# Graph convolution: the last node group's products, scalings and Relu on its 53 real columns in place of 128

**Trace summary.** One profiled execution on the slowest core, in us unless ns is written; L12 is line 12 of the kernel. 1 busy time (PEld: TensorE's weight loads), 2 busy tenths in 40 slices (PEclk: granted clock), 3 DMA queues, 4 the chain that ended last, 5 costly groups with the idle time before them and its releaser, 6 DMA issues. The chain is left out here.

```text
span 2327.2 us, 45208 instructions
## 1 busy us (share of the span) xinstructions
PE 1864.8 (80%) x11073; PEld 1408.3 (61%) x11073; DVE 1171.6 (50%) x3551; ACT 731.6 (31%) x1391; POOL 1399.0 (60%) x1436
## 2 busy tenths in 40 slices
PE   3665679999958888888886898888885888888986
PEld 3333334444436777666664676767773677777765
DVE  7999976535243444444442344444443344444443
ACT  6667644434341222222221122222221111111111
POOL 1333334433037777777755777777774777777774
PEclk8889889999968888888885878898787777777777
DMA  2000034442034555555534545545552444555442
GB/s 61 0 0 0 0 82 110 118 119 66 1 113 125 125 133 130 128 132 127 126 88 112 127 124 131 135 127 126 129 133 78 123 119 124 127 127 128 123 125 69
DMA packets 231861, 236.79 MB, mean 102 GB/s; under 512 B 77378, under 2 KB 198668, under 8 KB 231796
## 3 DMA queue, kind: packets, MB, share of 16 engines
q1 hardware_dynamic: 191860, 154.12, 24.9%
q0 software_dynamic: 39936, 81.87, 15.4%
HBM read 201.32 MB, written 34.51 MB: 101 GB/s over the span
## 5 line engine op out<-in xcount | busy, mean ns | idle before, releaser
L1690 POOL DMA_INDIRECT shared<-src_table,idx x1248 | 1187.0, 951 | 442.7 <-issue 379.9
L1739 ACT ACTIVATE shared<-bank,b_col 128x512 f32<-128x512 f32 x312 | 214.3, 687 | 877.1 <-PE bank L1834 873.9
L1834 PE MATMUL bank<-ident,shared 128*128 128x128 f32 x1248 | 286.8, 324 | 202.9 <-DMA shared<-src_table,idx 201.5
L1843 PE MATMUL bank<-w,shared 128*128 128x128 f32 x2496 | 429.8, 328 | 2.6 <-ACT shared L1739 2.6
L1853 PEld LDWEIGHTS bank<-shared 128*128 128x128 f32 x2496 | 396.6, 241 | 30.3 <-issue 17.6
L1853 PE MATMUL bank<-shared 128*128 128x39 f32 x2496 | 390.0, 317 | 20.8 <-DVE shared L1543 13.7
L1834 PEld LDWEIGHTS bank<-ident,shared 128*128 128x128 f32 x1248 | 192.0, 162 | 351.9 <-DMA shared<-src_table,idx 275.9
L1843 PEld LDWEIGHTS bank<-w,shared 128*128 128x128 f32 x2496 | 391.6, 239 | 3.4 <-issue 3.4
L1543 DVE TENSOR_TENSOR shared<-bank,b_neg 128x512 f32<-128x512 f32 x312 | 215.2, 690 | 236.0 <-PE bank L1843 234.2
L1827 PE MATMUL bank<-shared,w1c_pair 96*128 96x512 bf16 x624 | 223.8, 445 | 39.1 <-DMA shared<-edge_table 39.1
L1507 DVE COPY idx<-src_sb 128x4 int32 (+1 forms) x312 | 60.7, 195 | 370.4 <-PE bank L1834 356.8
(11 more groups left out here) (216 smaller groups left out, 1988.8 us busy)
## 6 DMA issues: line engine op xcount, KB each, us to landing
shared<-edge_table SPq DMA_DIRECT2D x312, 192.0 KB
shared<-dst_short SPq DMA_DIRECT2D x312, 117.0 KB
shared<-src_table,idx POOLq DMA_INDIRECT x1248
edge_table<-x_nm SPq DMA_DIRECT2D x104, 128.0 KB, 2.4
shared<-dst_table SPq DMA_DIRECT2D x312, 29.2 KB
x_nm<-in_edge_q SPq DMA_DIRECT2D x13, 512.0 KB, 3.6
edge_table<-x_nm SPq DMA_DIRECT2D x104, 64.0 KB, 1.8
dst_table<-shared SPq DMA_DIRECT2D x47, 96.0 KB
```

The lines of the kernel that those rows point to most:

```text
L1690: pool.indirect_dma_start(out=rows[:, j, :], out_offset=None, in_=src_old, in_offset=bass.IndirectOffsetOnAxis(ap=idx[:, j:j + 1].bitcast( ...
L1739: act.activation(r1[:, k % 2, :], z[k % 2][:, :], ACT.Relu, bias=b1_col[:, 0:1]).then_inc(relu1_done, 1)
L1834: ins = pe.matmul(z[k % 2][:, t * P:(t + 1) * P], rows[:, k * TPC + t, :], ident[:, :], start=False, stop=(t == TPC - 1), is_transpose=True)
L1843: ins = pe.matmul(y[k % 2][:, t * P:(t + 1) * P], r1[:, k % 2, t * P:(t + 1) * P], w2[:, :], start=True, stop=True)
```

**Starting point.**

- median of 3 runs: 2334.12 us (2327.57 to 2339.54)
- profiled execution: 2328.86 us, span 2327.2 us
- TensorE busy over the span: 1864.8 us (80%), weight loads 1408.3 us (61%)
- VectorE / ScalarE / GpSimd busy: 1171.6 / 731.6 / 1399.0 us
- the products of the layers (L1091): 1575 matmuls, first start 309.7 us, last 639.2 us
- of these with 512 / 128 columns: 1350 / 225
- a 512-column evacuation (L1255): 0.68 us

**Computes.**

```python
h = jnp.maximum(_layernorm(x, axis=-1), 0.0)
x = x + _L0_gnn_ref(h, edge_index, W1, b1, W2, b2, W3, b3)

def gcn_layer(x, W, b, src, dst, num_nodes):
    h = x @ W
    deg = jnp.zeros((num_nodes,)).at[dst].add(1.0) + 1.0
    dinv = jax.lax.rsqrt(deg)
    coef = dinv[src] * dinv[dst]
    msg = h[src] * coef[:, None]
    agg = jnp.zeros_like(h).at[dst].add(msg)
    agg = agg + h * (dinv * dinv)[:, None]
    return agg + b

x1 = relu(gcn_layer(x, W1, b1, ...)); x2 = relu(gcn_layer(x1, W2, b2, ...)); out = gcn_layer(x2, W3, b3, ...)
```

**Modification.** Two helpers give the real columns of a group; for the first six groups they are all 512, for the last 53. The products, the evacuation, the Relu and the second scaling take them in place of the group's whole width. The columns from 3125 to 3199 of `h_fm` are then no longer written in these layers.

```diff
+            def real(n):
+                b, nb = GROUPS[n]
+                return min(nb * P, N - b * P)
+
+            def real_cols(n):
+                b = GROUPS[n][0]
+                return slice(b * P, b * P + real(n))
...
                 def product(l, s, part, m):
-                    g, ng = GROUPS[m]
-                    return pe.matmul(bank[m][:, 0:ng * P], parts[:, s, part, :], count_bufs[(l * BLOCKS + s) % 3][:, cols(g, ng)],
+                    return pe.matmul(bank[m][:, 0:real(m)], parts[:, s, part, :], count_bufs[(l * BLOCKS + s) % 3][:, real_cols(m)],
                                      start=(s == 0 and part == 0), stop=(s == BLOCKS - 1 and part == 2))
...
                 def relu(l, n):
-                    act.activation(h_fm[:, cols(b, nb)], h_fm[:, cols(b, nb)], ACT.Relu, bias=bg[:, l:l + 1]).then_inc(relued, 1)
+                    act.activation(h_fm[:, real_cols(n)], h_fm[:, real_cols(n)], ACT.Relu, bias=bg[:, l:l + 1]).then_inc(relued, 1)
...
                 def evacuate(l, n):
-                    dve.tensor_tensor(h_fm[:, cols(b, nb)], bank[n][:, 0:nb * P], dinv[:, cols(b, nb)],
+                    dve.tensor_tensor(h_fm[:, real_cols(n)], bank[n][:, 0:real(n)], dinv[:, real_cols(n)],
                                       ALU.mult).then_inc(evacuated, 1)
...
                 def scale(l, n):
-                    dve.tensor_tensor(h_fm[:, cols(b, nb)], h_fm[:, cols(b, nb)], dinv[:, cols(b, nb)], ALU.mult).then_inc(scaled, 1)
+                    dve.tensor_tensor(h_fm[:, real_cols(n)], h_fm[:, real_cols(n)], dinv[:, real_cols(n)], ALU.mult).then_inc(scaled, 1)
```

More of the change, by code:

```diff
@@ L1176, in relu @@
                 def relu(l, n):
-                    b, nb = GROUPS[n]
                     act.wait_ge(evacuated, l * NG + n + 1)
-                    act.activation(h_fm[:, cols(b, nb)], h_fm[:, cols(b, nb)], ACT.Relu, bias=bg[:, l:l + 1]).then_inc(relued, 1)
+                    act.activation(h_fm[:, real_cols(n)], h_fm[:, real_cols(n)], ACT.Relu, bias=bg[:, l:l + 1]).then_inc(relued, 1)
                 first_part(0, 0)
```

**Forecast.** TensorE was taken to bound the dense layers. Saving 6.0 us in streamed blocks, less about 0.7 us in opening blocks, gave 5.3 us, with boundaries some 0.1 us either way: 2329 us, range 2321 to 2337.

**Effect.** Change in run time: -0.33%.

| | before | after |
|---|---|---|
| median of 13 runs | 2331.97 us (2327.16 to 2339.54) | 2323.26 us (2320.44 to 2330.26) |
| ratio | | 0.9967, 95% interval [0.9955, 0.9979] |
| profiled execution, span | 2328.86, 2327.2 us | 2320.44, 2318.8 us |
| products of the layers, first to last start | 309.7 to 639.2: 329.5 us | 309.4 to 632.6: 323.2 us |
| from the last product to the end of the span | 1688.0 us | 1686.2 us |

The kernel is 0.33% faster. By the interval that is 5 to 10.5 us of 2332. In the profiled pair 6.3 us lie in the stretch of the dense layers' products.

The account below looks back on a forecast made before the run.

Parts of the forecast that it names:

- The saving per product: Last group's products in the dense layers: 57 ns at 128 columns, about 28 ns at 53, so about 29 ns saved each.
- The number of products that count: Of 225 last-group products, 207 stand in streamed blocks and 18 in closing blocks; 207 x 0.029 = 6.0 us.
- the 0.7 us: Opening blocks: about 0.7 us taken off the gain for some 24 products, where TensorE waits for operands anyway.
- The boundaries: Layer boundaries, TensorE waiting for VectorE: 0.28 us evacuation perhaps 0.1 us shorter, twice; in all some 0.1 us either way.
- the closing products: 18 of the 225, in closing blocks: at layer boundaries shorter products only lengthen TensorE's wait for VectorE's evacuations.
- The other side: Streamed blocks: unhidden weight load makes slots 98 ns, not 57; 207 add 8.5 us, 2343 us; slower by over 0.5%: 0.04.
- The total: Whole kernel: 2329 us, range 2321 to 2337; within 0.5% 0.88, faster by over 0.5% 0.08.

**Why the prediction was right.**

**Main cause.** TensorE bounded the streamed blocks of the dense layers, busy for 60.00 of 60 us at clock 1.00, and each of the last group's products became 31 ns shorter there: a block of 21 products took 4.053 us before and 3.960 us after. The streamed blocks of the three layers, without the first of layer three, were 5.3 us shorter in the traces. With the products narrowed and the vector work left as it was, the kernel took 2324.68 us, ratio 0.9964 [0.9946, 0.9983] to before, against 0.9967 [0.9955, 0.9979] for the whole change; with the vector work narrowed and the products left, 2335.85 us and no gain.

**The saving per product: right, with a wrong picture of its floor.** The prediction took 57 ns for a product of 128 columns and 28 ns for one of 53, the latter from 39-column products whose starts were 27.5 ns apart, as if the pace of the weight loads set it. (Those four starts stood in 0.11 us, read to 0.01, so that 27.5 is good to 2.5 ns.) With the last group's products left out of the streamed blocks a block took 3.885 us, so that they cost 56 and 25 ns. With 64 columns in place of 53 they cost 29 ns: a floor of 27 to 28 ns would have given the same as with 53. At 53 columns and more the price follows the columns, at 2.4 GHz and with 2.5 to 3 ns on top. The two numbers of the prediction were each within 3 ns, and their difference, 29 ns, was 31.

The Trainium skill, "TensorE: Matmul & The Clock Gate", section "Back-to-back issue gap", states a gap of N / 2.4 + 2.5 ns for an isolated matmul, and for a stream of weight loads and matmuls, which this is, about 81 ns at 128 columns and about 131 ns at 512. The trace agrees with the formula (55.8 ns by it and 56 measured at 128 columns, 215.8 and 216 at 512) and not with the two figures for a stream, and the measurement decides. The section also gives products of 1 to 64 columns a floor of about 25 ns; the 25 ns at 53 columns agree with the floor and with the formula (24.6) alike, the 29 ns at 64 do not agree with the floor, and there the measurement decides for the formula (29.2).

**The number of products that count: right in size.** 207 of the 225 stand in streamed blocks, 6.0 us by the prediction, less 0.7 us for the opening of the first layer. At the measured 31 ns the 207 give 6.4 us. In the traces the streamed part of layer one, opening included, went from 97.6 to 95.8 us, 0.3 us less than its 23 blocks at 0.093 us (2.1) would give. So the 0.7 us were an overestimate. But the prediction had no term for layers two and three, where a product was only 28 ns shorter in the mean (16 blocks went from 68.63 to 67.27 us). There fp32 products follow every fourth block, and they took 0.02 to 0.03 us longer behind a product of 53 columns than behind one of 128, at twelve places 0.3 to 0.4 us; why is not shown. A saving put too small and losses left out nearly cancel, which is luck: apart from the first block of layer three (below), the streamed blocks gave 1.76, 1.68 and 1.88 us in the three layers, 5.3 us together.

**The boundaries: a miss that was covered by chance.** The prediction had them change by some 0.1 us in all, since TensorE waits for VectorE there. The evacuation did fall from 0.28 to 0.20 us. But at the end of layer one the closing part grew from 13.4 to 14.4 us: a conversion of VectorE took 2.94 us in place of 1.83, beside GpSimd's work on the edge features, and TensorE's wait for the scaling grew from 2.54 to 3.66 us. In the other direction the first block of layer three went from 7.8 to 6.2 us, because two scalings that had taken 3.46 us beside GpSimd's subtraction no longer met it. These two, -1.0 and +1.6 us, stand in the 6.3 us by which the stretch of the products fell (329.5 to 323.2). With GpSimd's operations on the edge features shrunk, the long scalings and conversions at the boundaries vanished before and after. The change then took 5.2 us from that stretch, 1.5 us having been lost in the closing of layer one, where the clock fell in the kernel after and not in the one before. Of the closing products the prediction said that they only lengthen a wait; that held at the two boundaries between layers, but at the end of layer three nothing waits, and the closing part, from its first to its last start, fell from 8.05 to 7.90 us, five slots at 31 ns.

**The other side.** The prediction's way to a slower kernel, a weight load of 98 ns that shows behind a short product and holds each slot at 98 ns, did not come about: the slots of 53 columns took 25 ns. Only the fp32 products behind such a slot grew, by 0.02 to 0.03 us a time.

**The total.** The forecast of 2329 us was 5.3 us under the 2334.12 us of three runs before. The median after was 2323.26 us, in the lower part of the range of 2321 to 2337 and 5.7 us under the forecast. Of these, 2.2 us come from the median before, which 13 runs put at 2331.97. A gain of 5.3 us was forecast and 0.33% of 2332, 7.7 us, was measured, with an interval from 5 to 10.5. The interval holds both the forecast and the 6.3 us of the traces; that the rest of the kernel, which is untouched, gave something too is not shown. The time from the last product to the end of the span was 1688.0 us before and 1686.2 after, and 1697.5 us in the run with 64 columns, so that this part moves by more than what is left to explain. Why the kernel with the narrowed vector work alone came out 0.22% slower stays open.

**What to carry to other kernels.**

Where TensorE is full and its matmuls follow one another, padding columns cost their streaming time even in a product that carries a whole weight load: count (columns cut) / 2.4 ns per product at a granted clock of 1.00 (75 columns: 31 ns both ways), in the stretches where the windows show TensorE busy throughout. That was measured down to 53 columns, and not below. Look too at what follows a product that becomes short: the fp32 products here gave a part back. The narrower evacuation, Relu and scaling by themselves brought no gain here. A small gain in a streamed part should be checked at the next hand-over between engines, where the new phase of another engine's work or a dip of the clock can give back or add as much as a layer gained.

**What the hardware showed that was not expected.**

VectorE and GpSimd stretch each other's operations when they meet: a VectorE scaling of 512 columns took 0.69 us alone and 2.12 us beside a GpSimd subtraction of 2.13 us, a conversion 1.83 us or, begun within such a subtraction, 2.94 us. It goes both ways: a conversion of GpSimd that took 1.04 us elsewhere took 2.53 us where VectorE had begun its own, of 1.83 us, 0.19 us earlier. With GpSimd's operations on the edge features cut to 8 columns none of the long ones near the boundaries was left; the three conversions of 2.01 to 2.88 us that stayed, between 539 and 548 us, ran beside GpSimd's additions of a bias. The Trainium skill, "SBUF — State Buffer", section "SBUF: two separate sides", describes a port pair that the two share under an exclusive lock, taken by a VectorE operation with two SBUF inputs when it meets a GpSimd operation that reads SBUF. The scaling has two such inputs and the subtraction reads SBUF, and the trace agrees: the scaling ended 0.54 us after the subtraction.

Both kernels with GpSimd's operations cut had the same 2.54 us wait of TensorE in the closing of layer one. Behind it the granted clock stayed at 1.00 in the kernel before the change and fell to 0.50, its lower level of 1.2 GHz, in the one after: eight fp32 products took 1.16 and 2.07 us, the closing part 11.75 and 13.21 us. What decides between the two is not shown. With the full splitting the clock fell at this place too, before and after the change: it was 0.83 in the mean from 408 to 418 us in both, and 0.73 with the products alone narrowed.
